# The first mask's quarters loaded on ScalarE's DMA queue instead of SyncE's

**Profile.** The page is one execution under the profiler, slowest core; times in us unless marked ns, Lnnn a source line. Parts: engine busy times, 40 slices in busy tenths (PEclk is TensorE's granted clock), DMA queues, the critical chain, the costliest instruction groups (busy, mean ns, idle before and its releaser), DMA issues.

```text
span 159.0 us, 2934 instructions; the slowest of 8 cores (155.1 to 159.0 us)
## 1 busy us (share of the span) xinstructions
PE 137.4 (86%) x1108; PEld 95.0 (60%) x1108; DVE 115.6 (73%) x252; ACT 91.2 (57%) x152; POOL 54.7 (34%) x66
## 2 busy tenths in 40 slices
PE   7999698778618998899999999996898759999990
PEld 7935493666416785556666665664757646455680
DVE  1435958897797539999999999997345357989630
ACT  3495535556511765999879898988312205853330
POOL 5400001100195006667676767666771010000000
PEclk9999999999995569999999999999999999999997
DMA  5899990744799999999700000005980000000000
GB/s 135 167 222 322 406 349 18 244 125 145 148 161 301 196 192 204 173 375 398 247 25 0 2 4 0 2 4 132 218 181 0 0 0 0 0 4 0 2 2 8
DMA packets 4703, 20.33 MB, mean 128 GB/s; under 512 B 784, under 2 KB 1296, under 8 KB 3600
## 3 DMA queue, kind: packets, MB, share of 16 engines
q1 hardware_dynamic: 4688, 20.13, 48.2%
HBM read 18.54 MB, written 1.59 MB: 127 GB/s over the span
## 4 chain that ended last, share of the span: by engine, by line
PE 66%; DVE 12%; issue 9%; DMA 7%; ACT 1%; SPq 1%; POOL 1%; POOLq 0%; DVEq 0%; ACTq 0%
PE ps L1130 18%; PE ps L1149 9%; PE ps L1111 6%; PE ps L948 6%; DMA keys_space<-k_dram 5%; PE ps L1245 4%; PE ps L971 3%; PE ps L1000 2%; DVE lg L785 2%; PE ps L1092 2%; PE ps L979 2%; DMA k_dram<-saved 2%; PE ps L1254 2%; PE ps L1265 2%; PE ps L1272 2%
## 5 line engine op out<-in xcount | busy, mean ns | idle before, releaser
L361 POOL TENSOR_TENSOR weighted<-pc,g_t 128x512 f32<-128x512 f32 x30 | 37.8, 1282 | 26.9 <-ACT pc L475 26.9
L785 DVE CUSTOM_DVE_ANT_0 lg<-ps,mask 128x2048 f32<-128x2048 f32 x16 | 36.6, 2290 | 4.0 <-PE ps L1111 3.5
L466 ACT ACTIVATE lg<-lg,cols 128x2048 f32<-128x2048 f32 x16 | 32.0, 2003 | 8.2 <-DVE cols L785 8.1
L1130 PE MATMUL ps<-start,lg 128*128 128x128 f32 x256 | 34.9, 281 | 0.9 <-ACT lg L466 0.9
L1130 PEld LDWEIGHTS ps<-start,lg 128*128 128x128 f32 x256 | 28.0, 143 | 12.6 <-issue 7.5
L795 DVE TENSOR_TENSOR weighted<-ps,g_t 128x512 f32<-128x512 f32 x34 | 21.7, 683 | 4.4 <-PE ps L1130 4.4
L948 PE MATMUL ps<-ones 128*128 128x128 f32 x96 | 16.9, 333 | 1.0 <-POOL ones L322 1.0
L475 ACT ACTIVATE pc<-ps 128x512 f32<-128x512 f32 x30 | 16.2, 584 | 2.4 <-PE ps L1130 2.4
L1149 PE MATMUL ps<-weighted,v 128*32 128x256 f32 x256 | 16.7, 384 | 0.0
L948 PEld LDWEIGHTS ps<-ones 128*128 128x128 f32 x96 | 15.6, 246 | 1.8 <-POOL ones L322 1.0
L320 POOL TENSOR_TENSOR rstd<-ve,minus_half 128x1 f32<-128x1 f32 x6 | 3.3, 543 | 35.6 <-DVE ve L572 35.6
(11 more groups left out here) (234 smaller groups left out, 220.7 us busy)
## 6 DMA issues: line engine op xcount, KB each, us to landing
keys_space<-k_dram SPq DMA_DIRECT2D x8, 384.0 KB
early<-in_wu SPq DMA_DIRECT2D x1, 2048.0 KB, 24.3
context<-in_wg SPq DMA_DIRECT2D x1, 2048.0 KB, 30.0
keys_space<-in_bgu SPq DMA_DIRECT2D x2, 1024.0 KB, 10.6
k_dram<-saved SPq DMA_DIRECT2D x6, 256.0 KB, 3.1
context<-in_ctx_t SPq DMA_DIRECT2D x2, 512.0 KB, 7.1
early<-in_mask SPq DMA_DIRECT2D x4, 256.0 KB, 8.5
context<-in_ctx_r SPq DMA_DIRECT2D x2, 512.0 KB, 9.2
```

What stands on the lines that cost most here:

```text
L361: pool.tensor_tensor(weights[i // 2 % 2][:, 4 * q:4 * q + 4, i % 2, :], pc[:, n % COPIES, :].rearrange("p (c n) -> p c n", c=4), g_t[:, 4 ...
L466: act.activation(ring[i % 3], ring[i % 3], ACT.Exp, bias=mn[:, i % 3:i % 3 + 1], scale=-1.0, accum_out=den1[:, i:i + 1]).then_inc(s["exp_r ...
L785: dve.tensor_tensor_reduce(ring[i % 3], ps[:, 0:4, :].rearrange("p a n -> p (a n)"), mask1[:, :], 1.0, FAR, ALU.add, ALU.min, mn[:, i % 3: ...
L1130: ins = tp(ps[:, bank, n * 128:(n + 1) * 128], ring[i % 3][:, c * 128:(c + 1) * 128], ident)
```

**Old kernel.**

| what | value |
|---|---|
| time, median of 3 runs | 164.11 us (160.09 to 172.1) |
| the profiled execution's own time | 160.77 us |
| its span, slowest of 8 cores | 159.0 us (155.1 to 159.0) |
| busy share of PE, DVE, ACT, POOL | 86%, 73%, 57%, 34% |
| DMA moved in the span | 20.33 MB, mean 128 GB/s |
| DMA engines' busy share, first five slices (4 us each) | 0.5, 0.8, 0.9, 0.9, 0.9 |
| chain that ended last, by engine | PE 66%, DVE 12%, issue 9%, DMA 7% |
| the same, DMA parts | keys read back 5%, keys written 2% |
| masks' four transfers, 256 KB each | median 8.5 us from issue to landing |
| columns' two transfers, 512 KB each | median 7.1 us from issue to landing |

**Computes.**

```python
x = x + xattn0(layernorm(x), ctx, ctx, mask_1xSxS2_if1, Wq, bq, Wk, bk, Wv, bv, Wo, bo)
# in it
scores = einsum('bsd,btd->bst', q, k) / sqrt(128)       # 128 x 2048
scores = where(mask == 0, -1e9, scores)
x = einsum('bst,btd->bsd', softmax(scores), v) @ Wo + bo
# then: gated linear attention, a mixture of experts, a 16-head cross attention
# on the same context (mask_BxSxS2_ik1), self attention, a soft mixture of 16 experts
```

**Change tried.** The four transfers of the first mask leave SyncE's program, where they stood behind the halves of the columns, and stand at the head of ScalarE's program, ahead of its first wait. Sizes, destinations and semaphores stay as they were. On SyncE the two halves of the columns now follow each other directly, and all later issues move up.

```diff
             for half in range(2):
                 at = slice(half * HALF, (half + 1) * HALF)
                 sp.dma_start(ctx_t[:, at], a["ctx_t"][:, at]).then_inc(s[f"ctxt_in{half}"], 16)
-                for q in (2 * half, 2 * half + 1):
-                    at = slice(q * 512, (q + 1) * 512)
-                    sp.dma_start(mask0[:, at].bitcast(I32), a["mask0"][:, at]).then_inc(s[f"mask0_in{q}"], 16)
             sp.dma_start(first[:, FIRST_NOW:], a["first"][:, FIRST_NOW:]).then_inc(s["firstb_in"], 16)
...
         @block.scalar
         def _(act):
+            for q in range(4):
+                at = slice(q * 512, (q + 1) * 512)
+                act.dma_start(mask0[:, at].bitcast(I32), a["mask0"][:, at]).then_inc(s[f"mask0_in{q}"], 16)
             act.wait_ge(s["first_in"], 16)
             act.activation(e1col, w["decay"], ACT.Exp, scale=-1.0).then_inc(s["decay_exp"], 1)
```

**Estimate beforehand.** Bound at the head by first loads, then PE with ScalarE and VectorE in turn. PE starting 2.1 us later, less 1 us recovered, gave net +1 to +2 on 160.8: 162.4 us, range 159.8 to 166.0.

**Effect.** Change in run time: +2.2%.

The changed kernel takes 163.77 us (median of 4, 163.46 to 164.07). Against the kernel before it is slower: ratio 1.0223, 95% interval 1.0176 to 1.0269; whether by more than 2% the interval leaves open. In some executions of any kernel here the cores of one die, or of both, show a lower granted clock and take longer; the times compared are those of the other executions, with the median of all in brackets.

The account below looks back on a forecast made before the run.

Parts of the forecast that it names:

- Nothing on the path waits for a mask: At the head: ScalarE widens the first two quarters at 9.37 us, straight after its decay work, so earlier masks save nothing.
- The first weights come 1.5 us later: At the first loads: 250 to 340 KB of mask comes beside 338 KB, some 1.5 us; `t` moves from 7.6 to 9.1.
- PE starts 2.1 us later: At PE's scores: 600 KB of mask beside the columns' first half, 3.5 us at 170 GB/s; landing 9.8 instead of 6.3.
- The 1.3 us that the columns were said to have to spare: Before PE's scores: the columns' first half lands at 6.3 us, PE starts on it at 7.66, 1.3 us to spare.
- 1 us comes back: At the scores' 128x512 passes: if PE's step to the faster pace stays in time, 1 us of the delay is recovered.
- Issuing the four transfers falls into ScalarE's idle time: At ScalarE's head: issuing four transfers costs under 2 us, ahead of 4.79 us, in idle time.
- The strongest way to slower: At the head: columns wait for 1 MB of mask (5.9 us less 1.3), PE's faster pace moves along; +4.5 us, 165.3 us.

**Why the prediction had the direction right and the size wrong.**

The prediction was 162.4 us, 1.6 us above the profiled run of before, from a delay of the first loads, part of which was to be won back. Measured were 163.77 us and a ratio of 1.0223 (1.0176 to 1.0269), some 3.5 us. The direction was right, and so was the stage in which the time is lost. Its size was not, and two terms of the sum failed. The delay at PE's first scores was put at 2.1 us and came out at 3.35; and 1 us was credited to PE's faster pace, which gave nothing back and cost a further 0.5.

The main cause of the loss: the 1 MB of the first mask, issued on ScalarE's queue at 0.7 us, travels together with the input (`start`) and the first weights (`first`), which all work waits for. The first weights were used at 7.74 us instead of 4.86 (mean of the cores; 9.60 instead of 4.79 on the slowest ones), and the output's store moved by 3.52 us. With narrow transfers of 32 KB in all on the second queue instead, as many rows and issues, the kernel took 159.70 and 161.24 us beside 162.04 before, and the first weights were used at 5.10. With the same megabyte in one transfer of a quarter of the rows they were used at 9.39 us, and the kernel took 163.31 us beside 162.04. With the masks on ScalarE's queue behind the input, and SyncE's later loads held until half of the mask was there, the first weights were used at 4.82 us and the kernel took 161.34 and 162.05 us, where the changed kernel took 166.48 to 166.81 on the same chip. So it is in the main the bytes beside the first loads, not the queue, the rows or the issues.

Point by point:

- **Nothing on the path waits for a mask, so earlier masks bring nothing.** True of two of the eight cores, and on the slowest by a hair: ScalarE widened the first quarter at 9.37 us, right after its decay work, but the quarter had landed only at 9.29. On six of the eight cores ScalarE waited for a mask before the change, 0.23 to 1.71 us at a time, and on none after it. What these waits were worth in time no run shows apart; the loss outweighed it. And the masks have only so much room: loaded behind the first weights they shared the engines with the loads that SyncE had meanwhile issued, took 16.6 us to land instead of 8.5, and the kernel took 170.28 and 170.94 us beside 162.04.
- **The first weights come 1.5 us later, for 250 to 340 KB of mask beside them.** This step failed, and it is the first of the two terms. They came 2.88 us later in the mean and 4.8 us on the slowest core. The estimate counted mask bytes against the 338 KB of the input and the first weights alone. In fact 0.77 MB had moved in all before `first` was complete in the kernel before, and after it 1.04 MB of SyncE's queue and 0.83 MB of mask. The transfer is complete with the last of its 16 semaphore updates, which came 1.3 us behind the eighth before (4.77 and 3.51 us) and 2.8 us behind it after (9.58 and 6.79); meanwhile what stands behind it is already moving. 0.83 MB at the 195 GB/s that the whole 1.87 MB make over 9.6 us are 4.3 us, an estimate made afterwards, not far from the 4.8.
- **PE starts 2.1 us later, when the columns land.** Too small, and on most cores the wrong releaser. Scores began 3.35 us later. On 6 of 8 cores PE did not wait for the columns at all: its work there followed `t`, the folded query, hence `first`. Only on two did the columns end a wait, of 0.78 and 3.20 us. The 1.3 us that the columns were said to have to spare were those of the slowest core: before the change PE waited for them on five of the eight, 0.39 to 1.93 us.
- **1 us comes back, because PE's step to the faster pace stays where it is in time.** This failed too, and it is the second term. The four passes of the scores took 3.63 to 3.78 us on all cores. On 4 of 8 they had taken 1.95 to 1.98 before, so these had nothing to win back and lost 1.8 us each at the passes. On the slowest core the second four began at 19.60 us, 4.54 later, still 7.1 us behind the first ones (7.4 before). PE had nothing to do for 4.78 us ahead of `first`, and its granted clock fell to 0.50 there, the 1.2 GHz level. The Trainium skill says in "TensorE: Matmul & The Clock Gate", section "Part 1: The HAM clock gate", that the array's default is the throttled state and activity releases it; by that rule an idle head moves the step along. The traces agree as far as they go: on all 24 cores of the three profiles in which PE stood idle ahead of `first` (1.22 to 5.05 us; the changed kernel twice, the mask in one transfer), the four passes took 3.45 to 3.78 us. It is not the only way to a slow start: the slowest core before took 3.78 us without such a gap. No run moved the idle time alone. In the mean the pace cost about 0.5 us on top (+3.35 at the scores, +3.87 at the second layer's first product with the keys).
- **Issuing the four transfers falls into ScalarE's idle time.** Held: 1.85 to 2.85 us from 0.72 on, and the narrow transfers with the same issues left the time unchanged. Placed later the same four held ScalarE for up to 5.02 us.
- **The strongest way to slower** (columns wait for the whole megabyte, the pace moves along, 165.3 us) had the pace right. What made most of the time was `first`, which that sentence left out.

**What to carry to other kernels.**

A second queue added no bandwidth at the head of this kernel (84 GB/s over the first 4 us, 117 before); it took the order away. What one queue sent last, two send together, so a small load that everything waits for pays for each megabyte that starts beside it, and a load on the free queue pays for all that the other queue may issue meanwhile. Keep first loads alone or in one queue, and if a bulk load moves to another one, gate it behind the first loads and hold the less urgent loads behind it (one wait on SyncE was worth 9 us here). To size such a delay, count all that moves until the urgent transfer is complete, not its own bytes, and read the waits of every core: the slowest one before was not typical, neither in its wait for the columns nor in its pace.

**What the runs showed of the hardware beyond this.**

- Large rows seem to crowd out small ones: with mask rows of 8192 bytes `first` (rows of 1684 bytes) was used at 9.39 us in the mean, with rows of 2048 bytes at 7.74, with rows of 64 bytes at 5.10. The same number of bytes (1 MB) stood behind the first two. With the 8192-byte rows one core's queues had passed 163 packets (0.16 MB) and 130 packets (1.02 MB) when its input was there at 8.18 us: alike in packets, not in bytes. The one issue also put the whole mask under way at once, which four issues spread over 1.85 to 2.85 us; the two were not told apart.
- The early rate fell with both queues full: 84 and 98 GB/s over 0 to 4 us in two profiles of the changed kernel (mean of 8 cores), 117 before, 129 with the mask in one transfer, 118 with the narrow ones. Why isn't settled; it was not tried apart, and the one-transfer run shows the delay without it.
- Four mask issues took 1.85 to 2.85 us at the head and 2.85 to 5.02 us when issued behind the first weights, with more traffic under way. That the traffic is the reason was not tried apart.
